# Conditional residual kernel on one core: values of phases 1 to 3 laid out by transfers through memory, and scores as two products on block-diagonal queries

## The chip, the cores and the metric

One core of one Trainium2 chip runs the kernel. The metric is device microseconds of one execution, median of several runs; lower is better. The engines are PE (TensorE, with its weight loads as PEld), DVE (VectorE), ACT (ScalarE), POOL (GpSimd) and SP (SyncE, which here only issues transfers).

## The reference, cut to what matters

The input x is 128 x 32 x 256 (batch b, token t, width d), float32, 4 MB. Four residual layers follow one another: a per-batch 32x32 channel mix (layer 0), windowed attention on a paged key and value cache (layer 1), a linear layer with low-rank adapters (layer 2), and another per-batch channel mix (layer 3). The change touches layer 1 only:

```python
q = _rope(_rms(x Wq)); k = _rope(_rms(x Wk)); v = x Wv      # H=8 query heads, G=4 key heads, HD=32
k_blocks = k_blocks.at[blk, :, off, :].set(k); v_blocks = v_blocks.at[blk, :, off, :].set(v)
k_all = k_blocks[block_tables]; v_all = v_blocks[block_tables]
scores = einsum('bghtd,bgsd->bghts', q, k_all) * SCALE
allowed = (kpos <= pos) & (kpos > pos - 128)                 # window of 128 keys
o = einsum('bghts,bgsd->bghtd', softmax(where(allowed, scores, -inf)), v_all)
x = x + o Wo
```

## The kernel before, in words

The first 210 us set up masks and indices, run layer 0, project keys, values and queries for all 4096 rows, write the new keys and values into merged blocks in memory, and gather what the first phase reads. Then four phases follow, each with 32 batches (PB = 32); phase 0 and phase 3 are written out, phases 1 and 2 are one loop body run twice (`phases`, line 248). A batch sees 11 blocks of 16 keys, that is 176 keys, in two chunks of 88 (KC).

POOL gathers the blocks of a phase during the phase ahead of it: 3 key gathers of 8 KB rows (line 503) and 11 value gathers of 2 KB rows (line 509) from the cache, and then the same 14 from the merged blocks. A row of `v_raw` holds one (batch, key head) pair, 176 keys x 32 floats. Keys are re-ordered and transposed by PE into `kT` at the end of the phase ahead (lines 677 to 684). Values need keys on the partitions: at steps 0 and 1 of each phase PE transposes `v_raw` in 16 groups of four 128x88 transposes (line 715, `VTR = (8, 8)`), and DVE and ACT move the groups in turn into `vK`, laid out [key, chunk, d, pair] (lines 1041 and 1250).

A phase is a row of steps, and every engine has its work for a step in a fixed order. In step s:

- PE takes the scores of batch s (line 700): four products with 32 rows of the contraction (one key head each) and 64 columns, after `shifted_done` of batch s-1, since there is one pair of score banks. Then it transposes the softmax of batch s-3 (line 729), and takes the product with the values of batch s-4 (line 739, called AV below): eight products, four heads times two chunks, 32 columns each, which need the transposed softmax moved by ACT (`pt_moved`). Then it may have a piece of the later layers ("y", "lo", "x3", "l3": `finish`, lines 641 to 672). A unit of 16 batches goes through these pieces: the second half of a phase in steps 0 to 11 of the next phase, the first half from step 21 on (`UNIT_AT`). From step 32 on PE transposes the keys of the next phase.
- DVE adds the mask to the scores and takes the maximum (line 1030, called the shift; it waits for `mask_ready`), and normalises batch s-1 (line 1054). Every eight batches it moves the accumulated AV out of bank 4 into `oT_ph` (line 1063, `o_moved`).
- ACT takes the two exponentials of batch s (line 1258) and moves the transposed softmax of batch s-3 (line 1268).
- POOL writes the mask of batch b (line 534) and then, from b = 2 on, issues one gather per batch (`gather`, lines 500 to 511). A mask may be written up to seven batches ahead. At b = 5 POOL waits until PE has transposed all the values (`vtr_done`), because the gather then overwrites `v_raw`; at b = 16 it waits for the first 14 gathers to land.
- SP loads the queries of the next phase (`load_q`, line 349; one transfer of 512 KB per half phase, after `s_done` 16 and 32), the rows and weights of the later layers, and stores the output (line 347).

## Time and profile before

| | us |
|---|---|
| median of 3 runs | 646.9 |
| range of the runs | 645.97 to 651.16 |
| the profiled execution, its own time | 650.83 |
| span of that execution, first to last instruction | 649.1 |
| granted TensorE clock, mean over the span | 0.92 of full speed |

All times in the rows below are of that one execution, in microseconds from the start of its span, unless marked ns. Phase 0 begins at 210.6 us (first scores), phase 1 at 308.4, phase 2 at 418.1, phase 3 at 529.8; the last 21 us are the second half of phase 3 on its way through the later layers.

### The profile page before, as it was taken

The numbers are of one execution on the slowest core, as the hardware profiler recorded it, in microseconds if no ns is written. First come the engines' busy times: TensorE is split into PE (matmuls) and PEld (weight loads), VectorE is DVE, ScalarE is ACT, GpSimd is POOL, SyncE is SP. The second block draws the span as 40 slices with busy tenths as digits, with TensorE's granted clock in tenths as the row PEclk, the third lists the DMA queues.
The fourth block names the chain that finished last, engine by engine and source line by source line (L and its number), as shares of the span: only waits on it lengthen the run. The fifth ranks groups of instructions, "written<-read, shape, count | busy, mean of one in ns | idle before, by whom it ended". The sixth has DMA issues, their size and how long they took to land.

```text
span 649.1 us, 15144 instructions
## 1 busy us (share of the span) xinstructions
PE 509.3 (78%) x4853; PEld 353.3 (54%) x4853; DVE 437.5 (67%) x1398; ACT 333.4 (51%) x917; POOL 273.1 (42%) x359
## 2 busy tenths in 40 slices
PE   0205996554756899898999999599998988999996
PEld 0204885443634666466656556365655675665653
DVE  7694999884795788655757866265786755686530
ACT  0303443151334778557557757244774764785552
POOL 4365566646562488603376701327690211121000
PEclk9967998776897979989999999888999999999899
DMA  7999766799886216203127301301640110010000
GB/s 132 150 397 381 228 201 171 229 392 418 291 291 198 68 44 199 81 18 113 57 65 210 124 9 52 115 14 54 188 137 24 46 55 1 26 51 3 17 18 32
DMA packets 56571, 85.99 MB, mean 132 GB/s; under 512 B 25491, under 2 KB 43651, under 8 KB 52904
## 3 DMA queue, kind: packets, MB, share of 16 engines
q0 software_dynamic: 14480, 48.52, 21.5%
q1 hardware_dynamic: 36064, 31.62, 16.3%
q10 hardware_dynamic: 5944, 4.84, 3.6%
q8 instruction: 42, 0.69, 0.4%
q14 instruction: 41, 0.34, 0.2%
HBM read 79.49 MB, written 30.49 MB: 169 GB/s over the span
## 4 chain that ended last, share of the span: by engine, by line
PE 46%; DVE 20%; DMA 12%; issue 11%; ACT 8%; POOL 1%; ACTq 1%; POOLq 0%; DVEq 0%; SPq 0%
PE bank L739 8%; PE bank L700 7%; PE bank L729 6%; PE bank L664 5%; DVE ring L1030 5%; PE bank L715 5%; DMA ring<-x_T 4%; PE bank L650 4%; PE bank L683 3%; ACT ring L1258 3%; PE bank L671 2%; PE bank L656 2%; PE bank L665 2%; DVE ring L892 2%; DVE ring L882 2%
## 5 line engine op out<-in xcount | busy, mean ns | idle before, releaser
L1030 DVE CUSTOM_DVE_ANT_0 ring<-bank,ring 128x176 f32<-128x176 f32 x256 | 120.4, 604 | 108.3 <-PE bank L700 102.1
L1258 ACT ACTIVATE ring<-ring 128x176 f32<-128x176 f32 x256 | 124.3, 490 | 90.2 <-DVE ring L1030 88.4
L534 POOL TENSOR_TENSOR ring<-mask_wide,cols 128x176 f32<-128x176 f32 x128 | 76.3, 601 | 169.1 <-DVE ring L1030 147.0
L739 PE MATMUL bank<-ring,arena 88*32 88x64 f32 x2048 | 93.6, 297 | 4.0 <-ACT ring L1268 2.3
L739 PEld LDWEIGHTS bank<-ring,arena 88*32 88x32 f32 x2048 | 75.9, 242 | 30.8 <-ACT ring L1268 15.5
L700 PE MATMUL bank<-arena,qT_ph 32*64 32x176 f32 x1024 | 70.9, 344 | 16.6 <-issue 7.3
L729 PE MATMUL bank<-ident,ring 128*88 128x128 f32 x512 | 83.4, 287 | 0.0
L1054 DVE TENSOR_SCALAR ring<-ring 128x176 f32<-128x176 f32 x256 | 77.4, 344 | 4.7
L1268 ACT ACTIVATE ring<-bank 88x512 f32<-88x512 f32 x128 | 76.6, 598 | 1.2 <-PE bank L729 1.1
L729 PEld LDWEIGHTS bank<-ident,ring 128*88 128x88 f32 x512 | 51.1, 125 | 31.5 <-DVE ring L1054 15.8
L509 POOL DMA_INDIRECT arena<-in_L_cond_v_blocks,slot_now x44 | 46.1, 1048 | 47.1 <-PE bank L715 38.4
L700 PEld LDWEIGHTS bank<-arena,qT_ph 32*64 32x64 f32 x1024 | 27.6, 134 | 58.4 <-issue 42.8
L590 PE MATMUL bank<-wqkv,ring 128*128 128x256 f32 x128 | 34.1, 413 | 26.1 <-ACT ring L1148 26.1
L509 POOL DMA_INDIRECT arena<-merged_v,slot_now x44 | 46.7, 1061 | 8.1 <-issue 7.7
L619 PE MATMUL bank<-wqkv,ring 128*128 128x256 f32 x128 | 41.1, 482 | 11.1 <-DMA ring<-x_T 11.1
L1258 ACT ACTIVATION_READ_ACCUMULATOR ring<-ring 128x1 f32 x256 | 48.6, 190 | 0.0
L1030 DVE DVE_READ_ACCUMULATOR2_ANT ring<- 128x1 f32 x256 | 47.5, 185 | 0.1
L664 PE MATMUL bank<-wT,xT_ph 128*128 128x256 f32 x128 | 38.1, 423 | 10.7 <-DVE small L988 10.7
L469 POOL DMA_INDIRECT block_rows<-arena,row_idx x32 | 32.7, 1022 | 26.2 <-DVE arena L928 20.6
L590 PEld LDWEIGHTS bank<-wqkv,ring 128*128 128x128 f32 x128 | 24.7, 203 | 31.1 <-ACT ring L1148 28.1
L619 PEld LDWEIGHTS bank<-wqkv,ring 128*128 128x128 f32 x128 | 30.6, 250 | 17.5 <-DMA ring<-x_T 12.3
L630 PE MATMUL bank<-ident,ring 128*128 128x128 f32 x64 | 13.6, 349 | 28.6 <-DVE ring L970 28.6
(198 smaller groups left out, 811.2 us busy)
## 6 DMA issues: line engine op xcount, KB each, us to landing
block_rows<-arena POOLq DMA_DIRECT2D x3, 2048.0 KB, 9.1
arena<-block_rows POOLq DMA_DIRECT2D x3, 2048.0 KB, 12.3
x_T<-ring SPq DMA_DIRECT2D x16, 256.0 KB, 2.2
ring<-x_T SPq DMA_DIRECT2D x16, 256.0 KB, 4.9
q_T<-ring SPq DMA_DIRECT2D x16, 256.0 KB, 4.8
qT_ph<-q_T SPq DMA_DIRECT2D x8, 512.0 KB, 4.4
xT_ph<-x_T SPq DMA_DIRECT2D x8, 512.0 KB
out<-ring SPq DMA_DIRECT2D x32, 128.0 KB, 1.7
```

The source lines that it names most:

```text
L509: g.indirect_dma_start(v_raw[:, ROW_G * r:ROW_G * (r + 1)], None, (v_by_head, merged_v_by_head)[n], bass.IndirectOffsetOnAxis(ap=slot_now[ ...
L534: g.tensor_tensor(masks[b % 8], mask_wide[:, bass.ds(at, KEYS)], cols[:, 15:16].broadcast_to([P, KEYS]), op=ALU.add).then_inc(S["mask_read ...
L590: last = mm(bank[2 + (r - 1) % 4][:, i * 256:i * 256 + 256], x1t[1 - s][:, c, i * P:i * P + P], wqkv[:, c, D:2 * D], start=c == 0, stop=c ...
L619: last = mm(bank[2 + s4][:, i * 256:i * 256 + 256], x1q[s4][:, c, i * P:i * P + P], wqkv[:, c, 0:D], start=c == 0, stop=c == 1)
L664: mm(bank[6][:, 0:D], xT_ph[:, c, rr], wT[:, c, :], start=c == 0, stop=False)
L700: last = mm(bank[g // 2][64 * (g % 2):64 * (g % 2) + 64, 0:KEYS], q_heads[HD * g:HD * g + HD, 64 * b:64 * b + 64], kT[HD * g:HD * g + HD, ...
L729: last = nc.tensor.transpose(bank[2 + b % 2][0:KC, (2 * c + j) * P:(2 * c + j + 1) * P], normed[b % PR][:, j, c * KC:c * KC + KC], ident[: ...
L739: last = mm(bank[4][HD * g:HD * g + HD, (b % 8) * 64:(b % 8) * 64 + 64], vK[0:KC, c, :, b * G + g], pT[b % 2][0:KC, c * 256 + g * 64:c * 2 ...
L1030: v.tensor_tensor_reduce(out=shifted[b % 3][:, j, :], in0=bank[j][:, 0:KEYS], in1=masks[b % 8], scale=-1.0, scalar=3.0e38, op0=ALU.add, op ...
L1054: v.tensor_scalar(normed[b % PR][:, j, :], probs[b % PR][:, j, :], p_inv[:, 2 * b + j:2 * b + j + 1], 1.0, ALU.mult, ALU.mult).then_inc(S[ ...
L1258: s_.activation(probs[b % PR][:, j, :], shifted[b % 3][:, j, :], ACT.Exp, scale=-1.0, bias=neg_max[:, 2 * b + j:2 * b + j + 1], accum_out= ...
L1268: s_.activation(pT[b % 2][0:KC, :], bank[2 + b % 2][0:KC, :], ACT.Copy).then_inc(S["pt_moved"], 1)
```

## The change

Values of phases 1 to 3 are no longer transposed by PE. POOL gathers them first (two value gathers per batch from b = 2 and b = 8, one key gather per batch from b = 14 and b = 17). When they have landed SP stores `v_raw` as it is to a buffer in memory, `v_keys`, in one transfer of 128 x 22,528 bytes, and ACT issues transfers that read it back with keys on the partitions, in runs of 32 floats: four transfers of 88 x 32 x 32 floats at step 21 of a phase for the first half of the next phase's batches, and four at step 3 of that phase for the second half (`VLOAD_AT = (21, 3)`). `vK` is now [key, chunk, pair, d] for this, and phase 0, which still transposes, writes it with a stride.

The queries are loaded block-diagonal into `q_bd` (four transfers of 32 x 16 x 64 floats per half phase, into a cleared buffer), so that one product covers two key heads: scores are two products with 64 rows and 128 columns, AV is four products with 64 columns and 128 moving elements, where each half of the result holds the own heads and the cross terms, which are not read. Bank 4 holds four batches instead of eight, and is emptied every four batches by two small copies on DVE and two on ACT (`own_heads`), of 32 partitions x 256 elements each.

```diff
+VLOAD_AT = (21, 3)
+        v_keys = dram("v_keys", [P, KEYS * HD])
+        v_keys_by_key = v_keys.rearrange("n (k d) -> k n d", d=HD)
-        vK = arena[:, 17408:25600].rearrange("p (c d n) -> p c d n", c=2, d=HD)
+        vK = arena[:, 17408:25600].rearrange("p (c n d) -> p c n d", c=2, d=HD)
+        def own_heads(b, g):
+            return (oT_ph[HD * g:HD * g + HD, :, (b - 3) * T:(b + 1) * T].rearrange("p h (b t) -> p b h t", b=4),
+                    bank[4][HD * g:HD * g + HD, :].rearrange("p (b g h t) -> p b g h t", b=4, g=2, h=GSZ)[:, :, g % 2])
...
             def load_q(ph, half):
-                sp.dma_start(q_heads[:, GSZ * UROWS * half:GSZ * UROWS * (half + 1)],
-                             q_T[:, bass.ds(ph * (GSZ * PROWS) + half * (GSZ * UROWS), GSZ * UROWS)]).then_inc(S[f"q_in{half}"], 16)
+                for g in range(G):
+                    sp.dma_start(q_bd[HD * g:HD * g + HD, 16 * half:16 * half + 16, 64 * (g % 2):64 * (g % 2) + 64],
...
                 if more:
-                    sp.wait_ge(S["s_done"], ph * PB + 16)
+                    sp.wait_ge(S["s_done"], ph * PB + 22)
                     load_q(ph + 1, 0)
+                    sp.wait_ge(S["v_merged_in"], 16 * RS * (ph + 2))
+                    sp.dma_start(v_keys, v_raw).then_inc(S["v_stored"], 16)
...
+            g.memset(q_all[:, 0:2048], 0.0).then_inc(S["q_clear"], 1)
             pool.wait_ge(S["qtr_done"], PAIRS)
+            g.memset(q_all[:, 2048:4096], 0.0).then_inc(S["q_clear"], 1)
...
-                        if b == 5:
-                            pool.wait_ge(S["vtr_done"], 16 * ph + 16)
+                        if b == 2:
+                            if later:
+                                pool.wait_ge(S["v_stored"], 16 * ph)
+                            else:
+                                pool.wait_ge(S["vtr_done"], 16)
                             hold(pool)
-                        if 2 <= b < 2 + NG:
-                            gather(0, b - 2)
-                        if b == 2 + NG:
-                            pool.wait_ge(S["orig_in"], 16 * NG * (ph + 2))
+                        if b == 8:
+                            pool.wait_ge(S["v_orig_in"], 16 * RS * (ph + 2))
                             hold(pool)
-                        if 2 + NG <= b < 2 + 2 * NG:
-                            gather(1, b - 2 - NG)
+                        if b == 17:
+                            pool.wait_ge(S["k_orig_in"], 16 * 3 * (ph + 2))
+                            hold(pool)
+                        for n, v0, k0 in ((0, 2, 14), (1, 8, 17)):
+                            for i in range(2 * (b - v0), min(2 * (b - v0) + 2, RS)):
+                                if i >= 0:
+                                    gather(n, 3 + i)
+                            if 0 <= b - k0 < 3:
+                                gather(n, b - k0)
...
-                        for g in range(G):
-                            last = mm(bank[g // 2][64 * (g % 2):64 * (g % 2) + 64, 0:KEYS],
-                                      q_heads[HD * g:HD * g + HD, 64 * b:64 * b + 64], kT[HD * g:HD * g + HD, b, :],
+                        for j in range(2):
+                            last = mm(bank[j][:, 0:KEYS], q_bd[64 * j:64 * j + 64, b, :], kT[64 * j:64 * j + 64, b, :],
                                       start=True, stop=True)
-                    if step < len(VTR):
+                    if not later and step < len(VTR):
...
-                        if b % 8 == 0 and (later or b):
-                            pe.wait_ge(S["o_moved"], 4 * ph + b // 8)
+                        if later and b % 16 == 0:
+                            pe.wait_ge(S[f"v_half{b // 16}"], 64 * ph)
+                        if b % 4 == 0 and (later or b):
+                            for half in range(2):
+                                pe.wait_ge(S[f"o_moved{half}"], 8 * ph + b // 4)
                         for c in range(2):
-                            for g in range(G):
-                                last = mm(bank[4][HD * g:HD * g + HD, (b % 8) * 64:(b % 8) * 64 + 64],
-                                          vK[0:KC, c, :, b * G + g], pT[b % 2][0:KC, c * 256 + g * 64:c * 256 + g * 64 + 64],
-                                          start=c == 0, stop=c == 1)
+                            for j in range(2):
+                                last = mm(bank[4][64 * j:64 * j + 64, (b % 4) * P:(b % 4) * P + P],
+                                          vK[0:KC, c, b * G + 2 * j:b * G + 2 * j + 2, :].rearrange("p g d -> p (g d)"),
+                                          pT[b % 2][0:KC, c * 256 + j * P:c * 256 + j * P + P], start=c == 0, stop=c == 1)
...
+            def load_values(half):
+                for c in range(2):
+                    for m in range(2):
+                        n0 = 64 * half + 32 * m
+                        act.dma_start(vK[0:KC, c, n0:n0 + 32, :], v_keys_by_key[c * KC:c * KC + KC, n0:n0 + 32, :]
+                                      ).then_inc(S[f"v_half{half}"], 16)
...
+                    if more and step == VLOAD_AT[0]:
+                        act.wait_ge(S["v_stored"], 16 * (ph + 1))
+                        act.wait_ge(S["av_done"], ph * PB + PB // 2)
+                        load_values(0)
+                    if later and step == VLOAD_AT[1]:
+                        act.wait_ge(S["av_done"], ph * PB)
+                        load_values(1)
```

The changed order at three places follows. The first is ACT in phase 0 around step 21. Before, each step is two exponentials (L1258) and the move of the transposed softmax (L1268):

```order
L1258 ACTIVATE ring<-ring 128x176 [waits shifted_done,norm_done]
L1258 ACTIVATE ring<-ring 128x176 [waits shifted_done]
L1268 ACTIVATE ring<-bank 88x512 [waits av_done,pt_done]
L1258 ACTIVATE ring<-ring 128x176 [waits shifted_done,norm_done]
L1258 ACTIVATE ring<-ring 128x176 [waits shifted_done]
L1268 ACTIVATE ring<-bank 88x512 [waits av_done,pt_done]
```

Now the four reads of `v_keys` stand between step 21 and step 22 (the same lines are L1290 and L1300 here):

```order
L1290 ACTIVATE ring<-ring 128x176 [waits shifted_done,norm_done]
L1290 ACTIVATE ring<-ring 128x176 [waits shifted_done]
L1300 ACTIVATE ring<-bank 88x512 [waits av_done,pt_done]
L1255 DMA arena<-v_keys 88x32x32 [waits av_done,v_stored]
L1255 DMA arena<-v_keys 88x32x32 x3
L1290 ACTIVATE ring<-ring 128x176 [waits shifted_done,norm_done]
L1290 ACTIVATE ring<-ring 128x176 [waits shifted_done]
L1300 ACTIVATE ring<-bank 88x512 [waits av_done,pt_done]
```

What `v_stored` waits for stands on SP; its list in phase 0 after the weights of layer 3, before:

```order
L350 DMA qT_ph<-q_T 128x1024 [waits s_done]
L347 DMA out<-ring 128x256 [waits l3_moved] x3
L350 DMA qT_ph<-q_T 128x1024 [waits s_done]
L347 DMA out<-ring 128x256 [waits l3_moved]
L251 UNCONDITIONAL_BRANCH
```

and now:

```order
L359 DMA q_all<-q_T 32x16x64 [waits s_done]
L359 DMA q_all<-q_T 32x16x64 x3
L386 DMA v_keys<-arena 128x5632 [waits v_merged_in]
L355 DMA out<-ring 128x256 [waits l3_moved] x3
L359 DMA q_all<-q_T 32x16x64 [waits s_done]
L359 DMA q_all<-q_T 32x16x64 x3
```

The store has come in behind the four query loads, which wait for the scores of batch 21.

The third place is POOL in phase 0, from the mask of batch 5 on before (each mask is a load of its offset, register work and the addition; one gather follows it):

```order
L534 TENSOR_TENSOR ring<-mask_wide,cols 128x176
L509 DMA arena<-in_L_cond_v_blocks,slot_now 128x512 [waits vtr_done]
L533 TENSOR_LOAD mask_at
L533 ISA x2
L534 ISA
L534 TENSOR_TENSOR ring<-mask_wide,cols 128x176
L509 DMA arena<-in_L_cond_v_blocks,slot_now 128x512
```

and now from the mask of batch 2 on:

```order
L552 TENSOR_TENSOR ring<-mask_wide,cols 128x176
L523 DMA arena<-in_L_cond_v_blocks,slot_now 128x512 [waits vtr_done]
L523 DMA arena<-in_L_cond_v_blocks,slot_now 128x512
L551 TENSOR_LOAD mask_at
L551 ISA x2
L552 ISA
L552 TENSOR_TENSOR ring<-mask_wide,cols 128x176
L523 DMA arena<-in_L_cond_v_blocks,slot_now 128x512 x2
```

The wait for the transposes moved from behind the mask of batch 5 to behind the mask of batch 2, and two gathers stand between masks.

## Rows read from the trace of the kernel before

**Rows 1.** The page: busy time of the engines (share of the span), and instructions.
```profile
PE 509.3 (78%) x4853; PEld 353.3 (54%) x4853; DVE 437.5 (67%) x1398; ACT 333.4 (51%) x917; POOL 273.1 (42%) x359
```
**Rows 2.** Busy time by stretch (columns as in its first line).
```profile
core 0: us, PE busy (x) PEld busy (x) DVE busy (x) ACT busy (x) POOL busy (x), PEclk, DMA share, GB/s
224.00:235.00 11.00, 11.00 (x124) 6.59 (x124) 8.83 (x33) 8.24 (x25) 9.89 (x13) 0.53 0.24 69
235.00:260.00 25.00, 23.00 (x364) 15.21 (x363) 22.34 (x91) 21.09 (x65) 20.98 (x25) 1.00 0.43 138
413.00:430.00 17.00, 10.09 (x57) 7.17 (x56) 4.22 (x11) 3.22 (x8) 1.71 (x3) 0.70 0.15 45
```
**Rows 3.** The chain of waits at the starts of phases 1 and 2 (start, us, what).
```profile
308.92 3.94 PE bank L715 x32
...
315.04 3.86 PE bank L715 x32
...
328.63 1.13 PE bank L664 x4
...
421.65 5.83 PE bank L715 x32
...
429.69 3.85 PE bank L715 x32
```
**Rows 4.** The same chain: AV at half clock; transposes, AV and scores at full clock.
```profile
230.30 0.73 PE bank L739 x11
...
263.54 0.57 PE bank L729 x4
264.11 0.65 PE bank L739 x8
...
266.67 0.50 PE bank L700 x8
```
**Rows 5.** Groups of instructions by line and form (count, busy us, mean ns, idle before).
```profile
L882 DVE TENSOR_TENSOR ring<-bank,ring 128x256 f32<-128x256 f32 x16 | 6.8, 425 | 0.5
...
L1063 DVE COPY small<-bank 128x512 f32<-128x512 f32 x16 | 10.9, 679 | 5.0 <-PE bank L739 5.0
```
**Rows 6.** POOL's timeline: gathers in a row before phase 0, then phase 0.
```profile
152.72 1.02 POOL L509 DMA_INDIRECT arena<-in_L_cond_v_blocks,slot_now  x1 [0.30 <-issue]
154.05 1.02 POOL L509 DMA_INDIRECT arena<-in_L_cond_v_blocks,slot_now  x1 [0.30 <-issue]
...
221.44 1.02 POOL L509 DMA_INDIRECT arena<-in_L_cond_v_blocks,slot_now  x1 [9.08 <-PE bank L715]
222.47 0.50 POOL L534 TENSOR_TENSOR ring<-mask_wide,cols 128x176 f32<-128x176 f32 x1
223.14 1.06 POOL L509 DMA_INDIRECT arena<-in_L_cond_v_blocks,slot_now  x1 [0.16 <-issue]
```
**Rows 7.** PE's timeline: scores of batch 18 in phase 0, of 21 and 23 in phase 1.
```profile
253.41 0.53 PE L700 MATMUL bank<-arena,qT_ph 32*64 32x176 f32 x8
...
366.32 0.53 PE L700 MATMUL bank<-arena,qT_ph 32*64 32x176 f32 x8
...
373.53 0.53 PE L700 MATMUL bank<-arena,qT_ph 32*64 32x176 f32 x8
```
**Rows 8.** Transfers: operation, count, KB each, median us from issue to landing.
```profile
block_rows<-arena POOLq DMA_DIRECT2D x3, 2048.0 KB, 9.1
...
merged_k<-arena ACTq DMA_DIRECT2D x3, 1024.0 KB, 9.9
...
arena<-in_L_cond_v_blocks,slot_now POOLq DMA_INDIRECT x44, 3.2
...
arena<-in_L_cond_k_blocks,slot_now POOLq DMA_INDIRECT x12, 4.9
```
**Rows 9.** ACT's timeline: the first of eight transfers in 128-byte runs.
```profile
12.20 0.34 ACTq L1105 DMA_DIRECT2D qT_ph<-w_by_b  x1
```
**Rows 10.** The chain of waits: the last of those eight, from issue to landing.
```profile
15.80 9.55 DMA xT_ph<-w_by_b
```

More of the change, by code:

```diff
@@ L380, in phase @@
                 store(ph, 3)
-            load_q(0, 0)
-            load_q(0, 1)
+            for half in range(2):
+                sp.wait_ge(S["q_clear"], half + 1)
+                load_q(0, half)
             phases(sp, phase)
@@ L506, in gather @@
                 else:
+                    done = ("v_orig_in", "v_merged_in")[n]
                     r = i - 3
@@ L517, in _ @@
                 gather(0, i)
[L518 removed]
+            pool.wait_ge(S["k_orig_in"], 16 * 3)
+            pool.wait_ge(S["v_orig_in"], 16 * RS)
             pool.wait_ge(S["merged_k_out"], 16 * WS)
@@ L686, in phase @@
             def phase(ph, later, more):
-                pe.wait_ge(S["merged_in"], 16 * (3 + RS) * (ph + 1))
+                if not later:
+                    pe.wait_ge(S["v_merged_in"], 16 * RS)
                 for half in range(2):
@@ L1032, in phase @@
                                                    accum_out=neg_max[:, 2 * b + j:2 * b + j + 1]).then_inc(S["shifted_done"], 1)
-                    if step < len(VTR):
+                    if not later and step < len(VTR):
                         for n in range(sum(VTR[:step]), sum(VTR[:step + 1])):
@@ L1037, in phase @@
                                 c, d4 = n // 8, n % 8
[L1038 to L1041 removed]
+                                dve.wait_ge(S["vtr_done"], n + 1)
+                                v.tensor_copy(vK[0:KC, c, :, 4 * d4:4 * d4 + 4].rearrange("p n d -> p d n"), bank[2 + n % 3][0:KC, :].rearrange("p (d n) -> p d n", d=4)
                                               ).then_inc(S["vtr_moved1"], 1)
@@ L1056, in phase @@
                     b = step - LAG - 1
-                    if b >= 0 and b % 8 == 7:
-                        i8 = b // 8
+                    if b >= 0 and b % 4 == 3:
                         dve.wait_ge(S["av_done"], ph * PB + b + 1)
                         if later:
-                            dve.wait_ge(S["y_done"], 4 * ph - 2 + 2 * (i8 // 2))
-                        v.tensor_copy(oT_ph[:, :, 256 * i8:256 * i8 + 256].rearrange("p h (b t) -> p b h t", b=8),
-                                      bank[4][:, :].rearrange("p (b h t) -> p b h t", b=8, h=GSZ)).then_inc(S["o_moved"], 1)
+                            dve.wait_ge(S["y_done"], 4 * ph - 2 + 2 * (b // 16))
+                        for g in range(2):
+                            last = v.tensor_copy(*own_heads(b, g))
+                        last.then_inc(S["o_moved0"], 1)
                     if later and step - 1 in PIECES:
@@ L1241, in phase @@
                         finish((2 * ph, 8 * ph), PIECES[step - 1 - UNIT_AT], not later)
-                    if step < len(VTR):
+                    if not later and step < len(VTR):
                         for n in range(sum(VTR[:step]), sum(VTR[:step + 1])):
@@ L1268, in phase @@
                         s_.activation(pT[b % 2][0:KC, :], bank[2 + b % 2][0:KC, :], ACT.Copy).then_inc(S["pt_moved"], 1)
+                    if more and step == VLOAD_AT[0]:
[5 more added lines that the diff above has]
+                        load_values(1)
+                    b = step - LAG - 1
+                    if b >= 0 and b % 4 == 3:
+                        act.wait_ge(S["av_done"], ph * PB + b + 1)
+                        if later:
+                            act.wait_ge(S["y_done"], 4 * ph - 2 + 2 * (b // 16))
+                        for g in range(2, 4):
+                            last = s_.activation(*own_heads(b, g), ACT.Copy)
+                        last.then_inc(S["o_moved1"], 1)
                     if more and 0 <= step - PB + 1 < 3:
```

55 lines of the change are left out of this document (26 added, 29 removed).

## The prediction

> **What bounds the kernel now.** First the busy times of the page: PE leads with 78% of the span, and no engine is full [rows 1]. So the bound changes by stretch, and the busy times by stretch come next [rows 2]. In the middle of a phase (235 to 260 us) DVE is busy 22.3 of 25 us at full clock, PE 23.0: a step of 1.9 us is a ring in which PE's scores wait for DVE's shift of the batch ahead. In steps 0 to 11 and from step 21 on the pieces of the later layers come on top, and PE sets the pace. At the start of phases 1 to 3 PE transposes the values, 3.94 and 3.86 us in phase 1, 5.83 and 3.85 us in phase 2 [rows 3]. The timelines of POOL and PE then say how far the engines that the change loads are from these rings.
>
> **The transposes that go.** In each of three phases 16 groups leave PE: 7.8 us in phases 1 and 3, 9.7 us in phase 2, with the DVE and ACT moves beside them. What is late next is the chain from the y pieces over DVE to the lo piece and to the first x3, which stood at 328.63 us, 20.2 us after the phase's first scores. Adding up its products and DVE moves I put it at about 13.4 us, so phases 1 and 3 give 6.8 us each and phase 2 some 8.7: 22 us in all, of at most 25.
>
> **The products.** Four transposes with 128 moving elements take 0.57 us, 0.14 each; eight AV products take 0.65 us at full clock and 0.73 us at half clock, so AV is not held by the streaming of its elements [rows 4]. Four AV products of 128 elements, two halves of the columns side by side, should cost no more than four such transposes, 0.57 us: 0.1 us less. PE sets the pace in 20 steps of phases 1 to 3 and in 12 of phase 0, 72 steps: -7 us. Unshown are both ends: half the instructions at half the time, -0.3 us x 72 = -22; the two halves one after another in both passes of float32, 8 x 0.14 = 1.1 us, +0.45 x 72 = +32. I take -7, by the transposes as the nearest row. Scores take 0.50 us now; two tiles side by side stream the same two passes, so 0; run singly, four passes of 176 elements at 0.14 x 176/128 = 0.19 are 0.77 us, +0.27 x 128 = +35.
>
> **POOL in phase 0.** Gathers in a row start 1.33 us apart; mask and gather in turn take 1.70 us, the mask 0.50 [rows 6]. Two gathers and a mask are then 3.0 us, where DVE takes a mask every 1.9. In phases 1 and 2 POOL is let go early, and PE's pieces make steps of about 3 us, so I cost it at nothing; 3 us a phase if that cover is gone. In phase 0 POOL is freed by the last transposes, and its first value gather starts at 221.44, as now, but behind mask 2 instead of mask 5. Mask 3 is then written at 221.44 + 1.33 + 1.03 + 0.5 = 224.3, masks 4 to 7 every 3.0 us to 236.3, mask 8 at 238.0. POOL then waits for the 11 gathers to land, 3.2 us after the last issue [rows 8], about 240.7; mask 9 at 243.6, mask 13 at 255.6, masks 14 to 17 every 1.7 us to 262.4. The key gathers land after 4.9 us, about 266.5, and mask 18 is written at 268.2. DVE could take batch 18 at 254.2 before (scores at 253.41) [rows 7]. No PE piece fills this time, for phase 0 has none before step 21: +14 us. Without the two waits for landings it is 7; with the turns of 2.0 us that this stretch partly shows it is 18.
>
> **ACT at step 21.** Call the end of batch 21's scores t0, 366.85 in phase 1 [rows 7]. SP issues the store of the values only after t0, behind four query loads, and ACT, in order, waits for it to land before its next exponential. Four issues at about 0.5 us put the store at t0 + 2.1. 2816 KB at the rate of the 2048 KB store in 9.1 us [rows 8] take 12.5 us: t0 + 14.6. Four reads at 0.5 us: t0 + 16.6. Two exponentials and a move, 1.6 us: the move that PE needs for AV of batch 19 comes at t0 + 18.2. Queued behind ACT's wait are the exponentials of batch 22 and all after; DVE and POOL stop behind them. PE has batch 22, both y pieces and the scores of 23, which in phase 1 carried it to 374.56 (373.53 and a softmax transpose), t0 + 7.7. It is idle for 10.5 us where it sets the pace, in phases 0, 1 and 2: +32 us. If the store landed before PE is dry, 0; with 9.1 us whatever the size 7.1 us a phase, 21; at the rate of the 1024 KB store in 9.9 us [rows 8] the store takes 27.2, and the idle time is 25 us a phase, 76.
>
> The Trainium skill, DMA: Bandwidth & Descriptors, Anatomy of one DMA, fits one transfer as about 2.0 us plus its bytes at 436 GB/s. By that the store would take an estimated 8.6 us, and the forecast would be some 12 us lower; the 2048 KB row is slower than this fit's 6.8, so the trace decides.
>
> The same reads at step 3 of phases 1 to 3 hold ACT for 2 us, of which PE's lo piece hides most: +2 in all. If issues stall behind full queues it is more (rivals). PE that waited came back at half clock: in 224 to 235 us it shows 0.53 of full speed after a stretch of waits, and the first transposes of phase 2, at a mean of 0.70, took 5.83 for 3.9 us [rows 2, 3]. Three new stalls: +3 us, between 0 and 6.
>
> **Small moves.** DVE emptied bank 4 in 0.68 us per eight batches; now two copies of 256 elements, 0.42 us each by the nearest form [rows 5], per four: 0.51 us more per four batches, 0.13 a step. It counts where DVE's ring is the pace, 9 steps in each of phases 1 to 3: +3.5 us, between 0 and 7. ACT's two copies fit its idle time in these steps. The memsets and the sixteen smaller query loads before phase 0 lie beside POOL's and SP's waits there; uncovered they would be 2 us each. The strided writes of phase 0 I cost at nothing, between -1 and +3.
>
> **The sum.** -22 - 7 + 14 + 32 + 2 + 3 + 3.5 = +25.5 us. Against the profiled execution's own 650.8 (its span is 649.1) that is 676.3; that execution lay 3.9 above the median of the runs, so against 646.9 I forecast 672 us. A difference of 1%, 6.5 us, is about what a measurement of this kernel can tell from no change.
>
> **Rivals.** First, faster: ACT's wait is covered. The store is the only price in it; if it lands by t0 + 6, the reads and the move are done as PE runs dry, the 32 and the 3 go, and with POOL at its lower end (7) the sum is -22 - 7 + 7 + 2 + 3.5 = -16.5: 630 us. For it speaks that little else moves at step 21; against it that no store of its size here was that quick. It turns the sign once the idle time falls below about 2 us a phase, so the store below 4 us, or, with AV at its lower end as well (-15 more), below about 9 us.
>
> Second, no change: the store at 9.1 us (21 instead of 32) and AV at -22 give -22 - 22 + 14 + 21 + 2 + 3 + 3.5 = -0.5: 646 us.
>
> Third, far slower: the reads in 128-byte runs come too late. A half phase reads 11,264 of them. The eight loads of layer 0's weights moved 4,096 from 12.20 to 25.35 us [rows 9, 10], in 13.2 us; at that rate a half takes 36 us, issued at t0 + 16, and step 4 of the next phase is over 70 us away, so there is no wait. At half that rate two halves take 145 us where a phase has about 118, PE waits for `v_half0` and `v_half1`, and three phases lose some 26 us each: 672 + 78 = 750 us. Against it: that stretch was one of crowded transfers.
>
> The Trainium skill, DMA: Bandwidth & Descriptors, Why a DMA increments its semaphore by 16 and not by 1, says that a transfer runs on the largest number of engines, up to 16, that divides its slowest dimension. For 88 rows that is 11, by which a half is an estimated 53 us and still in time. No row here shows a transfer of 88 rows.
>
> **How the numbers follow.** The forecast, ACT held by the store and POOL by its pairs of gathers, 0.58; the faster rival 0.19; no change 0.11; far slower 0.12. Of the forecast's own share a little falls within 1%. That makes faster 0.19, within 1% 0.13, slower 0.68. The forecast's own range, with the store between 9 and 18 us and POOL between 7 and 18, is 650 to 700. To leave out no more than 2 in 10 the range goes from 634, inside the faster rival, to 705, short of the far slower one.
>
> **What would show it right or wrong.** In the changed profile: ACT idle for 10 us or more before its reads of `v_keys`, released by that store, in three phases, and PE idle soon after; masks 3.0 us apart in phase 0, with DVE waiting for POOL up to batch 18; first x3 of phase 1 about 13 us after its first scores; AV near 0.57 us. Wrong: an ACT wait under 3 us, DVE in phase 0 waiting for PE rather than POOL, PE waiting for `v_half`, or scores above 0.6 us.

## The result, and the profile after

The changed kernel took 719.26 us in the median of four runs (715.77 to 719.86), the kernel before on the same chip 649.03 (645.97 to 651.21): a ratio of 1.1075, 95% interval 1.1007 to 1.1143. It is slower, as forecast, by 70 us instead of 25, and outside the range of 634 to 705.

The profiled execution has a span of 717.7 us at a mean granted clock of 0.854. The page's busy times, against [rows 1]:

```profile
PE 518.7 (72%) x3125; PEld 342.8 (48%) x3125; DVE 390.8 (54%) x1422; ACT 327.4 (46%) x957; POOL 263.1 (37%) x361
```

PE has 1,728 instructions fewer and is busy 9 us longer; DVE, ACT and POOL are less busy in a longer span. Everybody waits more. Where, the windows of phase 0 show, against [rows 2]:

```profile
core 0: us, PE busy (x) PEld busy (x) DVE busy (x) ACT busy (x) POOL busy (x), PEclk, DMA share, GB/s
224.00:235.00 11.00, 8.38 (x47) 4.92 (x45) 5.65 (x28) 5.34 (x20) 8.08 (x10) 0.66 0.23 61
235.00:260.00 25.00, 24.40 (x132) 15.01 (x132) 11.72 (x65) 13.74 (x47) 19.63 (x24) 0.50 0.28 78
260.00:282.00 22.00, 22.00 (x119) 13.81 (x120) 13.88 (x58) 12.69 (x42) 13.46 (x21) 0.50 0.52 159
282.00:306.00 24.00, 11.12 (x53) 5.42 (x52) 4.36 (x22) 4.29 (x16) 1.43 (x3) 0.64 0.92 198
```

From 235 to 282 us PE is full at a clock of 0.50, the lower of its two levels (1.2 GHz), where before it had 1.00 from 235 to 260 us. Behind that come 24 us in which PE is busy for 11.1, DVE for 4.4, ACT for 4.3 and POOL for 1.4: ACT's stall at step 21. The chain of waits tells it from the store on (start, us, what); the four ACTq pieces are the issues of the four reads:

```profile
283.41 9.23 DMA v_keys<-arena
292.63 0.02 issue
292.66 0.32 ACTq L1255
292.98 0.03 issue
293.01 2.63 ACTq L1255
295.64 0.03 issue
295.67 3.80 ACTq L1255
299.47 0.03 issue
299.50 3.52 ACTq L1255
```

The store lands in 9.2 us, less than the 12.5 I assumed; the reads, which I had at 0.5 us each, hold ACT for 10.4 us more. The same happens at step 3 of phases 1 to 3, where PE waits for ACT's move (timeline of PE, phase 1):

```profile
365.57 1.12 PE L768 MATMUL bank<-ring,arena 88*64 88x128 f32 x8 [5.34 <-ACT ring L1300]
```

Over the whole span PE waits six times for that move, 60.1 us in all (PE's waits: total, times, longest):

```profile
PE bank L768 <- ACT ring L1300: 60.1, 6, 16.3
```

At step 21 of phases 0, 1 and 2 it waits 12.9, 16.3 and 15.4 us, at step 3 of phases 1, 2 and 3 it waits 5.3, 6.0 and 4.1 us. After each of the six waits the first AV takes 1.12 us, as at half clock, instead of 0.66.

Two groups of the page hold something I hadn't looked for. The first two lines are of the kernel before, the last three of the changed one (count, busy us, mean ns, idle time before):

```profile
L1030 DVE CUSTOM_DVE_ANT_0 ring<-bank,ring 128x176 f32<-128x176 f32 x256 | 120.4, 604 | 108.3 <-PE bank L700 102.1
L739 PEld LDWEIGHTS bank<-ring,arena 88*32 88x32 f32 x2048 | 75.9, 242 | 30.8 <-ACT ring L1268 15.5
```
```profile
L1059 DVE CUSTOM_DVE_ANT_0 ring<-bank,ring 128x176 f32<-128x176 f32 x256 | 77.1, 338 | 169.3 <-PE bank L730 139.9
L768 PE MATMUL bank<-ring,arena 88*64 88x128 f32 x1024 | 98.1, 320 | 67.1 <-ACT ring L1300 60.1
L768 PEld LDWEIGHTS bank<-ring,arena 88*64 88x64 f32 x1024 | 63.0, 155 | 96.5 <-ACT ring L1300 69.4
```

DVE's shift, an unchanged instruction, fell from a mean of 604 to 338 ns, and weight loads of AV from 242 to 155 ns although each now loads twice as many columns.

### The profile page after: what moved, and what is told of

Same layout as the page of the kernel before. It is cut to its first block, busy times and chain, and to the rows that moved or that the text cites. A ratio compares the mean times of both kernels' runs of the same rounds, so it can differ in the third digit from the quotient of the medians.

```text
span 717.7 us, 11864 instructions
## 1 busy us (share of the span) xinstructions
PE 518.7 (72%) x3125; PEld 342.8 (48%) x3125; DVE 390.8 (54%) x1422; ACT 327.4 (46%) x957; POOL 263.1 (37%) x361
## 4 chain that ended last, share of the span: by engine, by line
PE 34%; DMA 16%; DVE 14%; issue 12%; ACT 9%; ACTq 8%; POOL 3%; POOLq 2%; SPq 1%; DVEq 0%
ACTq L1255 8%; PE bank L768 7%; PE bank L730 6%; PE bank L755 5%; DMA ring<-x_T 4%; DMA v_keys<-arena 4%; PE bank L693 4%; PE bank L679 2%; PE bank L700 2%; PE bank L712 2%; ACT ring L1290 2%; DVE ring L921 2%; DVE ring L911 2%; ACT ring L1300 2%; PE bank L685 2%
## 5 line engine op out<-in xcount | busy, mean ns | idle before, releaser
L1290 ACT ACTIVATE ring<-ring 128x176 f32<-128x176 f32 x256 | 110.8, 433 | 186.7 <-DVE ring L1059 96.1
L1059 DVE CUSTOM_DVE_ANT_0 ring<-bank,ring 128x176 f32<-128x176 f32 x256 | 77.1, 338 | 169.3 <-PE bank L730 139.9
L552 POOL TENSOR_TENSOR ring<-mask_wide,cols 128x176 f32<-128x176 f32 x128 | 63.1, 496 | 245.6 <-DVE ring L1059 180.1
L768 PE MATMUL bank<-ring,arena 88*64 88x128 f32 x1024 | 98.1, 320 | 67.1 <-ACT ring L1300 60.1
L768 PEld LDWEIGHTS bank<-ring,arena 88*64 88x64 f32 x1024 | 63.0, 155 | 96.5 <-ACT ring L1300 69.4
L730 PE MATMUL bank<-arena,q_all 64*128 64x176 f32 x512 | 84.1, 410 | 11.7 <-DVE ring L1059 10.0
L755 PE MATMUL bank<-ident,ring 128*88 128x128 f32 x512 | 92.3, 309 | 0.0
L1300 ACT ACTIVATE ring<-bank 88x512 f32<-88x512 f32 x128 | 74.1, 579 | 1.8 <-PE bank L755 1.4
L730 PEld LDWEIGHTS bank<-arena,q_all 64*128 64x128 f32 x512 | 44.5, 213 | 62.1 <-issue 43.9
L755 PEld LDWEIGHTS bank<-ident,ring 128*88 128x88 f32 x512 | 55.7, 134 | 29.4 <-issue 20.1
L618 PE MATMUL bank<-wqkv,ring 128*128 128x256 f32 x128 | 33.9, 411 | 25.8 <-ACT ring L1175 25.8
L647 PE MATMUL bank<-wqkv,ring 128*128 128x256 f32 x128 | 40.1, 473 | 15.5 <-DMA ring<-x_T 15.5
L1073 DVE RECIPROCAL ring<-ring 128x2 f32<-128x2 f32 x128 | 20.5, 160 | 55.4 <-ACT ring L1290 55.4
L1290 ACT ACTIVATION_READ_ACCUMULATOR ring<-ring 128x1 f32 x256 | 47.8, 187 | 0.0
L679 PE MATMUL bank<-small,woT 128*128 128x512 f32 x64 | 35.0, 676 | 1.2 <-DVE small L1090 1.2
## 6 DMA issues: line engine op xcount, KB each, us to landing
arena<-block_rows POOLq DMA_DIRECT2D x3, 2048.0 KB, 12.5
```

The source lines that it names most:

```text
L552: g.tensor_tensor(masks[b % 8], mask_wide[:, bass.ds(at, KEYS)], cols[:, 15:16].broadcast_to([P, KEYS]), op=ALU.add).then_inc(S["mask_read ...
L618: last = mm(bank[2 + (r - 1) % 4][:, i * 256:i * 256 + 256], x1t[1 - s][:, c, i * P:i * P + P], wqkv[:, c, D:2 * D], start=c == 0, stop=c ...
L647: last = mm(bank[2 + s4][:, i * 256:i * 256 + 256], x1q[s4][:, c, i * P:i * P + P], wqkv[:, c, 0:D], start=c == 0, stop=c == 1)
L730: last = mm(bank[j][:, 0:KEYS], q_bd[64 * j:64 * j + 64, b, :], kT[64 * j:64 * j + 64, b, :], start=True, stop=True)
L755: last = nc.tensor.transpose(bank[2 + b % 2][0:KC, (2 * c + j) * P:(2 * c + j + 1) * P], normed[b % PR][:, j, c * KC:c * KC + KC], ident[: ...
L768: last = mm(bank[4][64 * j:64 * j + 64, (b % 4) * P:(b % 4) * P + P], vK[0:KC, c, b * G + 2 * j:b * G + 2 * j + 2, :].rearrange("p g d -> ...
```

## The experiments

The experiments ran on three chips, which gave the kernel before medians of 653.5 to 654.6 us, and in each trace the part ahead of phase 0 has its own length. So ratios compare the times, and traces are compared by what lies between the first scores of phase 0 and the end of the span. A trace is one execution, and executions of one kernel lie some us apart (a_loads_on_sp 648.1 to 655.8), so differences of a few us between two traces tell little:

| kernel | ratio to before (95%) | span, first scores | between |
|---|---|---|---|
| before | 1 | 649.1, 210.6 | 438.5 |
| the changed kernel | 1.1075 (1.1007 to 1.1143) | 717.7, 211.7 | 506.0 |
| a_loads_on_sp | 0.9955 (0.9915 to 0.9995) | 654.0, 218.9 | 435.1 |
| b_early_store | 1.0733 (1.0683 to 1.0782) | 701.8, 217.9 | 483.9 |
| c_one_gather | 1.0970 (1.0935 to 1.1006) | 719.6, 218.8 | 500.8 |
| d_vk_layout | 0.9458 (0.9420 to 0.9496) | 616.2, 217.0 | 399.2 |
| e_products_only | no interval | 673.2, 217.6 | 455.6 |
| h_scores_only | 0.9571 (0.9491 to 0.9650) | 619.1, 217.4 | 401.7 |
| i_av_only | 0.9973 (0.9934 to 1.0012) | 651.7, 217.0 | 434.7 |
| g_trip_with_layout | 0.9515 (0.9450 to 0.9580) | 618.3, 216.3 | 402.0 |
| k_trip_keys_first | 0.9279 (0.9230 to 0.9328) | 600.9, 216.7 | 384.2 |
| j_warm | 1.0919 (1.0844 to 1.0995) | 710.1, 218.2 | 491.9 |
| f_split_reads | one run: 732.25 us | 730.4, 218.1 | 512.3 |
| f2_long_runs | one run: 678.03 us | 676.2, 218.5 | 457.7 |

### What holds ACT

**a_loads_on_sp.** ACT's wait and its reads go; SP issues them, half 0 behind its store, half 1 at the start of its phase.

```diff
-                    if more and step == VLOAD_AT[0]:
-                        act.wait_ge(S["v_stored"], 16 * (ph + 1))
-                        act.wait_ge(S["av_done"], ph * PB + PB // 2)
-                        load_values(0)
...
                     sp.dma_start(v_keys, v_raw).then_inc(S["v_stored"], 16)
+                    sp.wait_ge(S["v_stored"], 16 * (ph + 1))
...
+                    sp.wait_ge(S["av_done"], ph * PB + PB // 2)
...
+                    load_values(0)
...
```

> The changed kernel with the eight reads of the values per phase issued by SP instead of ACT (half 1 at the start of SP's phase, half 0 behind the store); ACT neither waits for the store nor issues. Theory 1, ACT being held in its order costs the time, by the wait for the store and by the issues of the reads (10.4 us per set of four in the trace of the changed kernel): the stalls at step 21 (about 17 us in each of three phases) and at step 3 (about 9 us in three phases) go, 719 - 78 = about 641 us, and exponentials run on through steps 3 and 21. Theory 2, the transfers themselves are late or crowd others out: PE then waits for the values instead, 700 us or more. Theory 3, as my prediction priced it, only the wait for the store counts: 719 - 34 = about 685 us.

651.94 us: 70.9 us less between first scores and end. PE's 60.1 us of waiting for ACT's move are gone, and its waits show none for the reads. So ACT's hold was the loss, and the reads are in time. The other 10.8 us have no run of their own; PE's return at half clock after each wait is the likeliest part of them. SP is now held for as long as ACT was, and no wait of PE is put down to it (timeline of SP):

```profile
290.59 0.49 SPq L398 DMA_DIRECT2D v_keys<-arena  x1
299.64 10.56 SPq L372 DMA_DIRECT2D arena<-v_keys  x4
```

**b_early_store.** The store alone moves ahead, in SP's order, of the wait for batch 21's scores and of the query loads. In phases 1 and 2 it then waits for the reads of the phase's own values, which lie in the same buffer.

```diff
+                    sp.wait_ge(S["v_merged_in"], 16 * RS * (ph + 2))
...
+                    sp.dma_start(v_keys, v_raw).then_inc(S["v_stored"], 16)
                     sp.wait_ge(S["s_done"], ph * PB + 22)
                     load_q(ph + 1, 0)
-                    sp.wait_ge(S["v_merged_in"], 16 * RS * (ph + 2))
-                    sp.dma_start(v_keys, v_raw).then_inc(S["v_stored"], 16)
```

> The changed kernel with the store of the values issued by SP as soon as they have landed, ahead of the wait for batch 21's scores and of the four query loads; ACT still issues the reads at step 21. Theory 1 (wait and issue both cost): the wait of some 11 us goes, the issue of 10.4 us stays and PE's cover of 7.7 us now hides most of it: the stall falls from about 17 to about 5 us in phases 0, 1 and 2, 719 - 35 = about 684 us; the stalls at step 3 stay. Theory 2, only the issue of the reads costs: 719 us as it was, within 5. Theory 3, only the wait costs: the whole stall goes, 719 - 51 = about 668 us.

702.15 us: 22.1 us less between first scores and end, where 35 was expected of the first theory. PE's wait for ACT's move falls from 60.1 to 34.3 us, at step 21 to 4.8, 6.8 and 5.4. The expectation had it fall to about 5 from 17, but it had been 12.9 to 16.3. The wait for the store was worth 7 us a phase; two thirds of the hold stay.

**f_split_reads and f2_long_runs.** What in a read holds ACT: its count, its bytes, or its runs.

```diff
-                    for m in range(2):
-                        n0 = 64 * half + 32 * m
+                    for m in range(4):
+                        n0 = 64 * half + 16 * m
...
```
```diff
-        v_keys_by_key = v_keys.rearrange("n (k d) -> k n d", d=HD)
+        v_keys_flat = v_keys.rearrange("n e -> (n e)").rearrange("(k n d) -> k n d", n=P, d=HD)
...
```

> The changed kernel with each of the four reads of a half cut in two: eight DMAs of 1,408 runs of 128 bytes instead of four of 2,816. If ACT is held by what each DMA has in runs, a set of eight holds it about 10.4 us as before, some 1.3 us each, and the time stays within 8 us of 719; if each DMA has its price whatever its size, a set holds it 21 us and the time rises by some 40 us.

> The changed kernel with the four reads of a half as large as before but from runs of 4 KB, one a partition (the values aren't laid out by key then: this part of the computation is left out). If the runs of 128 bytes hold ACT, a set of four now holds it under 3 us; at step 3 nothing is late, at step 21 the store's wait alone stays: 719 - 27 - 3 x 10 = about 662 us. If the bytes or the queue hold it, 10.4 us a set and 719 us stay.

The issues of the reads by line, in the changed kernel, the split one and the one with long runs, one fence each (count, then shortest, median and longest in ns):

```profile
L1255 ACTq DMA_DIRECT2D arena<-v_keys x24: 290/3212/4701, 292.7 to 614.5; - x24
```
```profile
L1255 ACTq DMA_DIRECT2D arena<-v_keys x48: 290/1543/3165, 298.1 to 629.2; - x48
```
```profile
L1255 ACTq DMA_DIRECT2D arena<-v_keys x24: 289/376/489, 299.2 to 576.4; - x24
```

Half as many runs take half the time (1.54 against 3.21 us), a set of eight 11.3 us in phase 0; the split kernel lost 6 us between first scores and end, within the 8 expected by runs. The same bytes in long runs take 0.38 us an issue, and with them 48.3 us go. So the short runs hold the engine: 3.2 us for 2,816 of 128 bytes, while the first read of a set is issued in 0.3. That one is quick fits a queue that takes so much ahead and then only at the pace of the transfer, but no run here tells this apart from other causes. The Trainium skill, DMA: Bandwidth & Descriptors, Issuing engines are not separate DMA queues, calls an engine's time to initiate a DMA "usually small relative to the DMA itself". Here it was 10.4 us for four reads of 352 KB; the traces don't show when such a read lands, but the store of twice the bytes landed in 9.2 us, so the time to issue was not small.

The two parts, 48.3 us of short runs and 22.1 of the store, make 70.4, near the 70.9 that a_loads_on_sp gave back. That they add up so well is partly chance. Both kernels were run once or a few times, and PE's wait for ACT's move falls by 44.9 us in f2_long_runs (to 15.2) and by 25.8 in b_early_store, together more than the 60.1 there were: the work that PE has left while ACT is held hides a part of either hold when the other is gone.

### Phase 0

**c_one_gather.** POOL issues one gather a step in phase 0; ACT's reads of that phase move to step 29.

```diff
-                        for n, v0, k0 in ((0, 2, 14), (1, 8, 17)):
-                            for i in range(2 * (b - v0), min(2 * (b - v0) + 2, RS)):
+                        each = 2 if later else 1
+                        for n, v0, k0 in ((0, 2, 14), (1, 8, 17)) if later else ((0, 2, 24), (1, 13, 27)):
+                            for i in range(each * (b - v0), min(each * (b - v0) + each, RS)):
...
```

> The changed kernel with one gather a step instead of two in phase 0 alone (values in steps 2 to 12 and 13 to 23, keys in 24 to 26 and 27 to 29; ACT's reads of half 0 in step 29 of that phase instead of 21). If POOL's pairs of gathers set the pace of phase 0, and the half clock there follows from PE's waiting for them, batch 21's scores come about 18 us earlier (262 instead of 280 us) and the granted clock in 235 to 260 us is near 1.0: about 701 us. If the half clock holds for another reason, steps of PE stay at 2.95 us and the time stays above 712 us. The stall for the store stays in all three phases by either.

717.62 us: 5 us less between first scores and end, where 18 was expected. Even these are not the pairs': behind the reads, now in step 29 of phase 0, PE waits 7.2 us where it waited 12.9. POOL is no longer the pace and the steps stay at 2.95 us: PE is, at half clock.

**j_warm.** c_one_gather with extra products in steps 2 to 5, where PE waited.

```diff
+                    if not later and 2 <= step < 6:
+                        for _w in range(6):
+                            mm(bank[7][:, :], ident[:, :], woT[:, :, :].rearrange("p h e -> p (h e)")[:, 0:512], start=True, stop=True)
```

> c_one_gather with 24 extra products of 128 x 512 on PE in steps 2 to 5 of phase 0, into a bank that is free there. If the half clock of phase 0 comes from PE's waiting in steps 1 to 5, and holds only because nothing there lifts it, the granted clock is 1.0 from step 7 or so on and the steps from batch 9 to 20 take 1.7 to 1.9 us instead of 2.95 (32.5 us for eleven in c_one_gather, then about 20); the extra products cost 14 to 27 us themselves, so the time says little: 710 to 730 us. If the new products can't hold the full clock in this phase, the steps stay at 2.95 us.

The same window in c_one_gather and in j_warm:

```profile
260.00:270.00 10.00, 10.00 (x59) 6.34 (x58) 4.88 (x23) 5.58 (x20) 8.27 (x12) 0.50 0.35 98
```
```profile
260.00:270.00 10.00, 8.37 (x81) 5.48 (x80) 7.95 (x39) 8.99 (x30) 7.77 (x11) 1.00 0.28 77
```

The eleven steps from batch 9 to 20 take 20.1 us (261.8 to 281.9) instead of 32.5, with the same products: the new products can run at full clock. These steps alone lost 12.4 us because PE fell to half clock in its waits at the phase's start and stayed there, though it was busy all the time. The kernel before fell as well (0.53 from 224 to 235 us [rows 2]) and came back to 1.00 with its own products; what in the new ones fails to lift the clock no run shows.

### The parts of the products

**d_vk_layout.** The kernel before, its values laid out with the 32 elements of a head side by side; nothing else. The moves that write them do so with a stride.

```diff
-        vK = arena[:, 17408:25600].rearrange("p (c d n) -> p c d n", c=2, d=HD)
+        vK = arena[:, 17408:25600].rearrange("p (c n d) -> p c n d", c=2, d=HD)
...
-                                          vK[0:KC, c, :, b * G + g], pT[b % 2][0:KC, c * 256 + g * 64:c * 256 + g * 64 + 64],
+                                          vK[0:KC, c, b * G + g, :], pT[b % 2][0:KC, c * 256 + g * 64:c * 256 + g * 64 + 64],
...
```

> The kernel before with the values kept as key, batch and head, element (elements side by side) instead of elements strided by 512 bytes; the moves of phases' first two steps write strided instead, all products as before. In the changed kernel DVE's shift took 0.34 us instead of a mean of 0.60. If the strided weight loads of the AV products slow DVE, the shift falls to 0.34 us here as well, DVE's busy time by about 40 us, and the steps where DVE is the pace shorten by up to 0.3 us: 630 to 642 us. If the eight products with 32 columns of weights slow it, whatever their layout, the shift stays near 0.60 us and the time within 5 us of before.

618.03 us, 5.4% faster than before, by a layout that is one line of this change. Its groups, and AV of one batch in its chain of waits:

```profile
L1030 DVE CUSTOM_DVE_ANT_0 ring<-bank,ring 128x176 f32<-128x176 f32 x256 | 77.0, 338 | 107.4 <-PE bank L700 100.6
L739 PE MATMUL bank<-ring,arena 88*32 88x64 f32 x2048 | 55.3, 226 | 5.7 <-ACT ring L1268 2.2
L739 PEld LDWEIGHTS bank<-ring,arena 88*32 88x32 f32 x2048 | 34.7, 109 | 32.7 <-ACT ring L1268 17.1
```
```profile
456.78 0.43 PE bank L739 x16
```

Weight loads of strided values took 242 ns, side by side 109; AV of a batch falls from 0.73 to 0.43 us; and DVE's shift, which runs beside AV, falls to 0.34. Before, one batch's two shifts show it (DVE's and PE's timelines at 244.5 us): the first alone, the second beside AV at less than half its speed.

```profile
244.56 0.34 DVE L1030 CUSTOM_DVE_ANT_0 ring<-bank,ring 128x176 f32<-128x176 f32 x1 [0.20 <-PE bank L700]
...
244.83 0.79 DVE L1030 CUSTOM_DVE_ANT_0 ring<-bank,ring 128x176 f32<-128x176 f32 x1
```
```profile
245.03 0.72 PE L739 MATMUL bank<-ring,arena 88*32 88x64 f32 x16 [0.16 <-ACT ring L1268]
```

How much of the 39 us comes from PE's shorter AV and how much from DVE's shorter shift no run here separates.

**h_scores_only, i_av_only, e_products_only.** On d_vk_layout, the block-diagonal scores alone, the AV products with the own-heads moves alone, and both; values are transposed by PE in all phases.

```diff
+                        for j in range(2):
+                            last = mm(bank[j][:, 0:KEYS], q_bd[64 * j:64 * j + 64, b, :], kT[64 * j:64 * j + 64, b, :],
...
```
```diff
+                            for j in range(2):
+                                last = mm(bank[4][64 * j:64 * j + 64, (b % 4) * P:(b % 4) * P + P],
...
```

> The kernel d_vk_layout with the block-diagonal scores alone (AV and the moves of bank 4 as before). Scores took 0.53 us as eight products and 0.57 as four (two a batch): 128 x 0.04 = +5, 618 to 628 us if the clock in phase 0 stays full after 240 us. If it is the two products on block-diagonal queries that leave PE at half clock in phase 0, batch 21 comes some 20 us later and the time is 635 to 650 us.

> The kernel d_vk_layout with the AV products of 64 columns of weights and the own-heads moves alone (scores as before). AV 0.66 us instead of 0.43 and the moves' wait of about 1.0 us per four batches, where PE or the ring is the pace: 618 + 20 to 45 = 638 to 663 us; with the half clock in phase 0 by it another 20. If the products cost no more than my prediction had it: 612 to 622 us.

> The kernel before with the values' layout of d_vk_layout and both new products (scores as two products on block-diagonal queries, AV as four products with 64 columns of weights, own heads copied out by DVE and ACT per four batches), but without the way through memory: PE transposes the values in all four phases, and POOL gathers as before. Theory 1, from the rows of d_vk_layout and of the changed kernel (AV 0.43 us for eight contiguous 32-column products against 0.66 for four of 64, an own-heads move that holds PE 1.0 us in four batches, phase 0 at half clock, +20): the products lose against d_vk_layout, 618 + 128 x (0.23 + 0.25) / 2 + 20 = about 665 us, between 640 and 685. Theory 2, as my prediction priced the products (-7): 605 to 620 us, below d_vk_layout.

By the traces scores cost 2.5 us and AV with its moves 35.5. The 2.5 is within the noise: h_scores_only took 620.8 and 620.9 us in two runs, one of them the trace, and 628.5 and 629.6 in two others. AV takes 0.66 us instead of 0.43 in every batch, and once in four batches come ACT's two moves, which the chain of i_av_only shows ahead of PE; what each of the two costs no run separates:

```profile
478.76 0.37 ACT small L1283
479.14 0.39 ACT small L1283
479.53 0.14 issue
479.67 0.66 PE bank L747 x8
```

The Trainium skill, TensorE: Matmul & The Clock Gate, Part 3: Packing small matmuls — row/col tiling, says that products in different column tiles of the array run side by side. An estimate from that: eight products of 32 columns and 64 elements go four abreast, four of 64 columns and 128 elements two abreast and each twice as long, so AV doubles. It grew from 0.43 to 0.66 us, one and a half times: the direction agrees, the size doesn't, and no run here varied the width alone.

e_products_only took 671.16 to 675.03 us in three runs and 651.84 in a fourth. Its profiled execution is of the three, and from 235 to 282 us at a clock of 0.50 like the changed kernel:

```profile
235.00:260.00 25.00, 25.00 (x136) 15.72 (x138) 13.41 (x67) 13.97 (x48) 18.13 (x24) 0.50 0.35 106
```

The fourth is the time of i_av_only, and its mean granted clock over the span is 0.955 where the three have 0.893 to 0.908. So with both products phase 0 mostly, but not always, stays at half clock. In the trace the products cost 56.4 us, the two parts alone 38.0; the other 18.4 are put down to the clock, which j_warm and the fourth run support but don't measure.

### The way through memory

**g_trip_with_layout.** d_vk_layout with the store and the reads, all on SP, and one gather a step in phase 0, values first: the edits of a_loads_on_sp, b_early_store and c_one_gather, beside

```diff
-                    if step < len(VTR):
+                    if not later and step < len(VTR):
...
```

> The way through memory without the new products: d_vk_layout, values of phases 1 to 3 laid out by the store and the eight reads, all issued by SP (store as soon as the values have landed), one gather a step in phase 0. The transposes of three phases go (22 us by my prediction) and nothing of ACT's hold is left: 618 - 22 = about 597 us. If the reads crowd other transfers out, or come late, or if SP's own holds delay the loads of queries and the outputs: 610 to 640 us, with PE waiting for DMA at the start of phases 1 to 3 or at step 20.

620.69 us, no gain. Phase 1 begins 18.7 us after d_vk_layout's (323.5 against 304.8); by batch 5 of phases 2 and 3 the lag is 11.7 and 2.2 us (441.5 and 527.8 against 429.8 and 525.6), so 7 and 16 us are won back. In phase 0 the key gathers fell among the store and the reads, and POOL waited 13.1 us for them (timeline):

```profile
287.08 1.00 POOL L531 DMA_INDIRECT arena<-merged_k,slot_now  x1 [13.08 <-DMA arena<-in_L_cond_k_blocks,slot_now]
```

**k_trip_keys_first.** Keys first in phase 0, the store and the reads behind the outputs.

```diff
-                        for n, v0, k0 in ((0, 2, 14), (1, 8, 17)) if later else ((0, 2, 24), (1, 13, 27)):
+                        for n, v0, k0 in ((0, 2, 14), (1, 8, 17)) if later else ((0, 5, 2), (1, 19, 16)):
...
```

> g_trip_with_layout with phase 0's gathers in the order of the kernel before (keys first, one gather a step, values of the merged cache up to step 29), and SP's store and reads of that phase after the outputs. There the key gathers crowded with the store and the reads and phase 1 began 19 us later than in d_vk_layout; phases 2 and 3 began 7 and 16 us nearer. If the crowding was the loss, phase 1 begins as in d_vk_layout (305 us) and gains little, as its values come late, and phases 2 and 3 keep their 16 us: about 604 us, ratio 0.925. If the way through memory takes back elsewhere what the transposes give, 615 us or more.

605.45 us, 7% below the kernel before and the best here. So the crowding was the loss, though which of the two moves took it away this run doesn't tell. Phase 1 begins with d_vk_layout's (303.9 against 304.8 us) and gains little, as its values come late:

```profile
321.12 0.65 PE L792 MATMUL bank<-ring,arena 88*32 88x64 f32 x16 [6.77 <-DMA arena<-v_keys]
```

## Why the direction was right and the size wrong

Between first scores and end the change cost 506.0 - 438.5 = 67.5 us. The traces divide it, each part by the difference of two of them, so the parts add up by construction; what e_products_only lost beyond the two products alone stands for phase 0. The forecast's terms stand beside:

| part | measured | by | forecast |
|---|---|---|---|
| transposes of phases 1 to 3 | -20.5 | a_loads_on_sp against e_products_only | -22 |
| layout of the values | -39.3 | d_vk_layout | 0 |
| AV products and own-heads moves | +35.5 | i_av_only | -7 + 3.5 |
| scores | +2.5 | h_scores_only | 0 |
| phase 0 beyond that | +18.4 | e_products_only | +14 |
| ACT's hold | +70.9 | a_loads_on_sp | +32 + 2 + 3 |

Of the 42 us between the forecast's 25.5 and the 67.5, ACT's hold makes 34. The transposes' part compares two traces that both run phase 0 at half clock; k_trip_keys_first against d_vk_layout gives -15.0 for the same transposes, with 6.8 us of waiting for the values in it.

**The step that failed** is "Four reads at 0.5 us", and with it "The same reads at step 3 of phases 1 to 3 hold ACT for 2 us". The mechanism, ACT held in its order and PE running dry behind it, was right; the reads' term was 2 us for what measured 10.4. At step 21 PE waited 12.9, 16.3 and 15.4 us where I had 10.5 each, 44.6 in sum for 32, although the store was quicker than I had it; at step 3 it waited 15.5 us where I had 2 in all. I costed an issue as an issue, though the row of the eight loads in 128-byte runs [rows 9, 10] was used for their landing. Behind the first, those loads were issued in 0.51 us each, but they are 512 runs each where a read of the values is 2,816 (four of the eight, shortest, median and longest in ns):

```profile
L1105 ACTq DMA_DIRECT2D xT_ph<-w_by_b x4: 509/510/513, 12.6 to 15.8; - x4
```

The rival that named queues priced them at the reads' coming late, not at ACT's standing still, and a_loads_on_sp refutes the late reads in the changed kernel: PE was in time.

**The store** was oversized: 9.2 us, not 12.5. The sentence that priced 9.1 us had 21 us left in three phases, with the reads at 2 us. That b_early_store, which takes the wait for the store away beside reads of 10.4 us, won 22.1 is another sum and near it by chance. The estimate by the fit of the Trainium skill (DMA: Bandwidth & Descriptors, Anatomy of one DMA), 8.6, was the nearer one here. The page gives that fit for transfers on gpsimd's path, which the prediction leaves out, and SP issued the store, so that it came near shows little. Behind crowded transfers the same store took a median of 14.6 us in k_trip_keys_first.

**The transposes** came as worked out, and the first x3 of phase 1 stood 12.6 us after its first scores (345.0 and 357.60), where I had about 13.

**The products** look right in sum (-1.3 for -3.5). AV in the changed kernel takes 0.66 us where the kernel before took 0.72 to 0.74 by its timeline, and four transposes beside it take 0.64, so the step from transposes to products was sound, too. What the prediction didn't see is that the layout alone, for which its sum has no term, brings the old eight products to 0.43 us: the new products threw away most of what their own layout had won. I had read AV as 0.65 us at full and 0.73 at half clock from pieces of the chain [rows 4] that hold eight and eleven of a batch's sixteen instructions; the timeline has 0.72 to 0.74 and 0.78 to 0.80 for all sixteen. That the time hardly changes with PE's clock I took for a reason to expect little, and didn't ask what held it: that was the hint at the strided loads.

**Phase 0** was called by POOL's pairs, +14. Masks came 3.0 us apart, as worked out, but under them PE took 2.95 us a step at half clock, and c_one_gather, without the pairs, left the steps at 2.95. The two paces were equal by chance, so the size came near for a reason that wasn't the cause.

## What to carry to other kernels

Ask of a DMA not only when it lands but how long its issuer stands: thousands of short runs belong on an engine whose next instructions nobody waits for, and a wait in an in-order engine costs what is queued behind it. A change of several parts is worth taking apart: here the layout alone was worth 39 us, and the rest of the change, ACT's hold above all, more than used it up. An operand read in strides by one engine can slow another that never touches it, so a group whose mean lies far above its shortest is a question to ask before the change.

## What was not expected of the hardware

Strided weight loads slowed other engines: with the values side by side, and nothing of theirs changed, DVE's shift went from 604 to 338 ns, ACT's exponential from 490 to 433 (L1258) and POOL's mask from 601 to 510 (L534). That it is the loads' stride, and not the time AV takes, is the likeliest reading, as the shift beside the slower AV of the changed kernel also took 338 ns. Which path the engines share, and whether each is slowed by the loads or one of them by another, no run shows.

In the changed kernel PE stayed at a granted clock of 0.50 for 47 us while it was busy 46.4 of them, and the extra products of j_warm ahead of that stretch kept it at 1.00 in the same steps.
